# Channel-major PSUM layout for a depthwise convolution on TensorE

**Profile.** How to read it: one execution, slowest core, us unless ns; L and a number is a source line. 1 busy time by engine, 2 the same in 40 slices (tenths; PEclk the granted TensorE clock), 3 DMA queues, 4 the chain that set the end, 5 groups by cost and what they waited for, 6 DMA issues and landing times.

```text
span 635.0 us, 26356 instructions; the slowest of 8 cores (623.0 to 635.0 us)
## 1 busy us (share of the span) xinstructions
PE 544.1 (86%) x12117; PEld 414.4 (65%) x12117; DVE 351.8 (55%) x542; ACT 278.3 (44%) x419; POOL 303.3 (48%) x203
## 2 busy tenths in 40 slices
PE   0789999899799999998899999899899999995453
PEld 0556767678667767788566777688577777783221
DVE  8786777642376666623556667413657766332321
ACT  2765666531375644512564455312565553115000
POOL 8344344424557666316476664315577563147000
PEclk9989999898999999999999999798999999897767
DMA  7932232212389999520799999420698976213569
GB/s 182 295 39 39 36 37 38 43 27 36 43 128 161 156 151 129 94 45 2 116 131 163 151 150 147 64 36 2 110 178 122 118 111 78 53 35 67 117 117 167
DMA packets 229885, 62.15 MB, mean 98 GB/s; under 512 B 225424, under 2 KB 229136, under 8 KB 229520
## 3 DMA queue, kind: packets, MB, share of 16 engines
q1 hardware_dynamic: 229776, 60.47, 61.7%
HBM read 14.05 MB, written 12.85 MB: 42 GB/s over the span
## 4 chain that ended last, share of the span: by engine, by line
PE 76%; DVE 7%; DMA 5%; SPq 5%; issue 3%; ACT 3%; POOL 0%; ACTq 0%; DVEq 0%; POOLq 0%
PE ps L492 20%; PE ps L548 15%; PE ps L578 14%; PE ps L505 12%; PE ps L597 10%; DMA O<-vc 4%; PE ps L521 3%; SPq L312 3%; ACT vc L717 2%; DVE bna L808 2%; DVE O L871 1%; SPq L317 1%; DMA PT<-ph 1%; PE ps L463 1%; ACT xf L678 1%
## 5 line engine op out<-in xcount | busy, mean ns | idle before, releaser
L492 PE MATMUL ps<-xn,wqk 128*128 128x392 f16 x768 | 147.0, 340 | 9.6 <-DVE taps L898 3.8
L492 PEld LDWEIGHTS ps<-xn,wqk 128*128 128x128 f16 x768 | 70.2, 98 | 66.4 <-issue 15.2
L597 PE MATMUL ps<-O,wp 128*128 128x392 f16 x384 | 81.9, 368 | 34.7 <-DMA O<-vc 33.9
L505 PEld LDWEIGHTS ps<-wv,xn 128*64 128x64 f16 x3072 | 88.0, 110 | 22.6 <-issue 19.5
L548 PE MATMUL ps<-vc,PT 64*64 64x64 f16 x3072 | 98.2, 235 | 4.1 <-issue 2.9
L505 PE MATMUL ps<-wv,xn 128*64 128x128 f16 x3072 | 98.1, 220 | 2.5 <-issue 2.5
L578 PE MATMUL ps<-vc,taps 128*128 128x64 f16 x1536 | 90.9, 251 | 9.1 <-DVE O L871 5.6
L393 POOL TENSOR_TENSOR Pn<-Pn,rs 128x784 f32<-128x784 f32 x32 | 48.0, 1501 | 105.0 <-DVE rs L862 105.0
L548 PEld LDWEIGHTS ps<-vc,PT 64*64 64x64 f16 x3072 | 92.4, 125 | 8.5 <-issue 4.8
L578 PEld LDWEIGHTS ps<-vc,taps 128*128 128x128 f16 x1536 | 89.0, 127 | 11.4 <-DVE O L871 6.2
L597 PEld LDWEIGHTS ps<-O,wp 128*128 128x128 f16 x384 | 37.6, 104 | 72.1 <-DMA O<-vc 30.3
(11 more groups left out here) (66 smaller groups left out, 538.1 us busy)
## 6 DMA issues: line engine op xcount, KB each, us to landing
out_x<-xb SPq DMA_DIRECT2D x64, 196.0 KB, 4.2
xb<-in_x SPq DMA_DIRECT2D x34, 196.0 KB, 5.1
xb<-in_x SPq DMA_DIRECT2D x2, 1568.0 KB, 16.0
xb<-in_x SPq DMA_DIRECT2D x2, 784.0 KB, 11.6
xb<-in_x SPq DMA_DIRECT2D x2, 588.0 KB, 8.2
PT<-ph SPq DMA_TRANSPOSE x64, 4.0
O<-vc SPq DMA_TRANSPOSE x64, 4.6
O<-in_w_qk_t SPq DMA_DIRECT2D x1, 512.0 KB, 6.1
```

The source lines that it names most:

```text
L492: m = nc.tensor.matmul(tokens(ps[:, QKB + g % 2, 0:ROW]), wqk[:, u, kc, h * P:(h + 1) * P], xn[:, v, r % 2, kc, :, 0:T], start=(n == 0 and ...
L505: m = nc.tensor.matmul(ps[DH * e:DH * (e + 1), VB + b, j % WB * CP:(j % WB + 1) * CP], xn[:, u, r % 2, kc, j], wv[:, v, kc, e], start=(n = ...
L597: m = nc.tensor.matmul(tokens(ps[:, bank + ob, 0:ROW]), wp[:, u, e, ob * P:(ob + 1) * P], xc_t(r)[:, v, :, DH * e:DH * e + T], start=(n == ...
```

**Old kernel.**

| | before |
|---|---|
| time, median of 3 runs | 636.33 us (634.86 to 638.38) |
| profiled execution, its own time | 637.01 us |
| its span on the slowest core (core 0) | 635.0 us |
| spans of the 8 cores | 623.0 to 635.0 us |
| mean granted TensorE clock, core 0 | 0.951 |
| TensorE matmul busy | 544.1 us, 86% |
| VectorE, GpSimd, ScalarE busy | 351.8, 303.3, 278.3 us |
| convolution's matmuls (L578), busy | 90.9 us for 1536 |

**Reference program.**

```python
xw = ...                                      # batch norm, then windows of 49 tokens
q, k = split(einsum('oc,bchw->bohw', w_qk, xw))
v = einsum('oc,bchw->bohw', w_v, xw)
x_spa = softmax(q @ k.T * scale) @ v          # 4 heads of 64, inside a window
c3, c5, c7 = _depthwise(v, w_conv3), _depthwise(v, w_conv5), _depthwise(v, w_conv7)   # inside a window
xc = x_spa * attn_w + c3 * c3_w + c5 * c5_w + c7 * c7_w + v
out = x + einsum('oc,bchw->bohw', w_proj, windows_to_image(xc))
```

**Change tried.** The convolution's matmul writes channel c of a bank to 64 neighbouring floats, where it wrote every eighth float from c on. The two engines that take a bank out read it as windows by channels through `conv_bank`, so their reads now step by 64 floats from channel to channel; what they write keeps its order. `v_parts` is written for more than one group of four windows to a bank; with four windows in a bank it names the same addresses as before.

```diff
         def v_parts(u, r, b):
-            x0 = (r * N2 + b * WB) // YW
-            return (vq[:, u, x0], ps[:, VB + b].rearrange("p (y c) -> p c y", y=YW))
+            x0, n = (r * N2 + b * WB) // YW, WB // YW
+            return (vq[:, u, x0:x0 + n], ps[:, VB + b].rearrange("p (x y c) -> p x c y", x=n, y=YW))

         def conv_bank(n):
-            return (ps[:, CONVB[n]].rearrange("p (w c) -> p w c", c=CB), O_all[:, :, n * CB:(n + 1) * CB])
+            return (ps[:, CONVB[n]].rearrange("p (c w) -> p w c", c=CB), O_all[:, :, n * CB:(n + 1) * CB])
...
                             at = (u * CP + cp) * TAPW
-                            to = ps[:, bank].rearrange("p (x y c) -> p x y c", y=YW, c=CB)[:, :, :, c]
+                            to = ps[:, bank, c * NW:(c + 1) * NW].rearrange("p (x y) -> p x y", y=YW)
                             m = nc.tensor.matmul(to, taps[:, at:at + P], vq[:, v, :, cp],
                                                  start=(m8 == 0), stop=(m8 == NP - 1))
...
-                nc.scalar.mul(tmp[:, m % 2], ps[:, CONVB[n]], 1.0 / (UP * UP_OUT)).then_inc(conv_act, 1)
+                nc.scalar.mul(tmp[:, m % 2].rearrange("p (w c) -> p w c", c=CB), conv_bank(n)[0],
+                              1.0 / (UP * UP_OUT)).then_inc(conv_act, 1)
```

**Outcome.** Change in run time: -2.7%.

| | before | after |
|---|---|---|
| time, median of 4 runs each | 635.6 us (634.58 to 638.38) | 617.95 us (617.4 to 621.6) |
| ratio after / before, 95% interval | | 0.9728 [0.9678, 0.9777] |
| spans of the 8 cores, profiled execution | 623.0 to 635.0 us | 604.9 to 615.4 us |
| convolution's matmuls (L578), busy | 90.9 us | 53.4 us |
| mean granted TensorE clock, slowest core | 0.951 (core 0) | 0.921 (core 4) |

The change makes the kernel 2.7% faster, 17.65 us between the medians. In some executions of these kernels the cores of one die are granted a lower clock and take some per cent longer; every ratio here leaves those out, and where the profiled execution was one, its views are those of core 0, on the other die.

The account below looks back on a forecast made before the run. The prediction took the convolution stages to be bounded by TensorE. Its terms, 0 us for the load and matmul pairs and 0 us for the evictions, summed to no change: 636 us, range 622 to 639.5 us.

Parts of the forecast that it names:

- The step that failed: Convolution's pairs of weight load and matmul: paced by loading 128 stationary columns, which output order doesn't touch; 0 us.
- the weight-load reading: Convolution: 136 cycles a pair lies just over the stationary operand's 128 columns, so loading them sets the pace; 0 us.
- The argument from half the clock: Convolution: 11 or 12 matmuls per microsecond at half clock against 22, so the pace is TensorE's own cycles.
- the two readings: Convolution's pair: paced by loading 128 stationary columns (0 us), or by strided writes at two cycles a column (623 us).
- 0.58 for no change: Whole kernel: the chance given to a time within 0.5% of before, forecast 636 us.
- The rival on the fast side: Convolution: strided writes pace the pair, which falls to 30 ns; 13 us over four images, 623 us; faster: 0.32.
- The first half: Fast rival's term, each image's convolution: only four banks ahead of P's split and transposes gain in full, 2.6 us.
- The second half: Fast rival's term, each image's convolution: GpSimd's eight adds take about 10.1 us against TensorE's 10.89, freeing 0.8 us.
- the bound by GpSimd: Convolution's second half: GpSimd's eight adds, about 10.1 us, limit the fast rival's gain there to 0.8 us.
- The evictions: Convolution's 64 PSUM evictions: the new 256-byte read step should cost nothing, 0 us.
- the way to slower: Evictions double; mostly hidden under TensorE, but each image's last is waited for: 0.7 us four times, 639 us; slower: 0.10.

**Why the prediction was wrong.**

**The main cause of the gain** is the order in which the convolution's matmul writes PSUM. With a channel's values on every eighth float, a pair of weight load and matmul took 56.7 ns; with neighbouring floats it takes 30.4 ns, and the 1536 matmuls' busy time falls from 90.9 to 53.4 us. With the old writes alone put back the ratio to the kernel before was 0.9959 [0.9893, 1.0024], and 192 pairs took 10.89 us as before; with the old reads alone put back it was 0.9664 [0.9534, 0.9794], and 192 pairs took 5.85 us.

**The step that failed: the pair was read as paced by loading its 128 stationary columns, so 0 us.** The 136 cycles of a pair (56.7 ns at 2.4 GHz) lay near 128 columns of stationary and near twice 64 columns of moving operand, and the weight-load reading was taken. The changed kernel loads the same 128 columns every 30.4 ns, 73 cycles, so a load can't have been what took 136. The difference, 63 cycles, is one more cycle for each of the 64 columns: by this estimate two cycles a column where the writes stand alone, one where they come in pairs. The argument from half the clock (half as many matmuls a microsecond, so a number of TensorE's own cycles) was true, but told the two readings apart in no way. In the changed kernel, too, 19 matmuls begin in a microsecond at half the granted clock and 34 at full, where it was 9 and 18 before: the cost of a lone write about doubles at half the clock, so it is counted in TensorE's cycles as well.

What could have settled the choice is a row of a weight load as wide under another kind of write; the trace had none with so short a moving operand, so 0.58 for no change was too much. The Trainium skill's "TensorE: Matmul & The Clock Gate", section "LDWEIGHTS (loading the stationary operand)", gives about the number of columns over 1.2 in nanoseconds, which would be 107 ns for 128 columns. As the spacing of such loads the traces disagree with it: they follow one another every 30.4 ns (the record of one lasts 103 ns in the mean; they overlap), and the measurement decides.

**The rival on the fast side had the mechanism right:** the pair is paced by its strided writes, at two cycles a column, and falls to about 30 ns. Its sum, 13 us and 623 us (its terms give 13.6), fell short of the measured 17.65 us between the medians. The convolution of an image runs in two halves of eight banks, with the last row's attention between them, and the rival had a term for each; both can be set against the traces, image by image, as means of the eight cores. The first half, sized 2.6 us because the last row's P (the softmax weights, transposed by DMA) is waited for, came out about right: from the first convolution matmul to the last row's attention it takes 2.7, 2.0, 2.7 and 2.3 us less (in the last image of the slowest cores 8.51 against 10.82), and TensorE then waits 2.0 to 3.2 us for P's transposes. The second half, sized 0.8 us because GpSimd's eight adds take 10.1 us against TensorE's 10.89, was too small in all four: up to what follows it, it takes 3.8, 3.8, 5.0 and 1.8 us less. The sum also had the rest of the kernel at nothing, which takes 5.8 us longer; that this error runs against the other is luck.

In the first three images the next image's scores wait for ScalarE's last copy into `tmp`, and with two buffers that copy needs only the first six adds. These rows are the start of the second half and the scores that follow the second and the third image, kernel before, core 0 (start us, us, line, and the idle time before):

```profile
290.18 10.89 PE L578 MATMUL ps<-vc,taps 128*128 128x64 f16 x192 [1.39 <-DVE O L871]
301.98 0.96 PE L521 MATMUL ps<-k,q 64*64 64x49 f16 x96 [0.90 <-issue]
...
432.07 12.52 PE L578 MATMUL ps<-vc,taps 128*128 128x64 f16 x192 [1.39 <-DVE O L871]
445.49 0.96 PE L521 MATMUL ps<-k,q 64*64 64x49 f16 x96 [0.90 <-issue]
```

And of the changed kernel, core 4:

```profile
285.08 8.03 PE L578 MATMUL ps<-vc,taps 128*128 128x64 f16 x192 [1.39 <-DVE O L872]
294.00 0.98 PE L521 MATMUL ps<-k,q 64*64 64x49 f16 x96 [0.90 <-ACT tmp L711]
...
420.14 7.16 PE L578 MATMUL ps<-vc,taps 128*128 128x64 f16 x192 [1.39 <-DVE O L872]
428.49 0.96 PE L521 MATMUL ps<-k,q 64*64 64x49 f16 x96 [1.18 <-ACT tmp L711]
```

From one to the other it is 11.80 and 13.42 us before, 8.92 and 8.35 us after: 2.9 and 5.1 us less (with the clock in both: the 12.52 and the 8.03 us are stretches that run in part at half of it). Only in the last image, where the projection follows at once and needs every add, does the bound by GpSimd hold: 18.83 us from the second half's start to the projection before, 17.24 us after, 1.6 us less. That is still twice 0.8: before, the eighth add waited 1.38 us for ScalarE's last copy and ended 11.54 us after the half's start, later than the 10.89 us of TensorE; in the changed kernel it ends 10.04 us after it.

**How 37.5 us of TensorE's work become 18.** Taken from the traces of all eight cores, as means: the four convolution stages (first convolution matmul to the first matmul of what follows the last) take 128.7 us before and 104.7 us after, 24.1 us less. TensorE's busy time in them falls by 36.7 us (the 37.5 us are between the two slowest cores), and its idle time grows by 12.6: 10.2 us for P's transposes, 2.4 us at the stages' ends. The half clock of the second halves is inside these numbers. The rest of the kernel takes 500.3 us before and 506.1 after, 5.8 us more. Of that, 3.7 us are idle time, most of it waits for `O`'s transposes, which aren't ready sooner by as much as TensorE comes sooner. The other 2.0 us are busy time, all of it in the same 384 matmuls of the projection (80.8 us before, 82.8 after), at a lower mean clock. Core 4, the stretch with the first image's convolution and one that begins in the last's, busy time by windows, before:

```profile
136.00:166.00 30.00, 27.03 (x497) 25.39 (x492) 8.54 (x14) 6.53 (x11) 12.42 (x10) 1.00 0.13 19
...
544.00:577.00 33.00, 23.88 (x468) 23.44 (x465) 8.28 (x12) 12.44 (x17) 16.48 (x12) 0.94 0.20 39
```

and after (the columns are us, then busy us of PE, PEld, DVE, ACT and POOL with counts, PEclk, DMA share, GB/s):

```profile
136.00:166.00 30.00, 22.22 (x650) 19.70 (x646) 10.76 (x15) 9.74 (x15) 14.64 (x11) 0.89 0.21 28
...
544.00:577.00 33.00, 15.37 (x247) 11.16 (x242) 11.17 (x16) 11.26 (x14) 18.42 (x12) 0.71 0.32 61
```

The windows are fixed times, so the second holds more of the idle tail after the change; but in both, TensorE works less and is granted a lower clock. One projection shows what that costs. Core 4, the first projection among the third image's rows, before and after:

```profile
311.90 2.21 PE L597 MATMUL ps<-O,wp 128*128 128x392 f16 x12 [2.59 <-DMA O<-vc]
```

```profile
303.39 3.85 PE L597 MATMUL ps<-O,wp 128*128 128x392 f16 x12 [3.46 <-DMA O<-vc]
```

After a wait of 3.46 us in place of 2.59, the same 12 matmuls take 3.85 us in place of 2.21; the mean granted clock is 0.79 over the 8 us from 302 us on, and 1.00 over those from 311 us on in the kernel before.

**The evictions were judged rightly at 0 us:** 598 ns on ScalarE before and after, 688 and 687 ns on VectorE, as the v copies' step of 512 bytes had suggested. So the way to slower, a doubled eviction and 639 us, didn't come about.

**What to carry to other kernels.**

Lay a matmul's output out so that neighbouring columns land on neighbouring floats of PSUM, and let the evicting engine turn the order: here, with 64 columns, the turned reads were free, and the lone writes cost a second cycle a column (no other width was run). When two readings of a pace give the same number of cycles, no scaling with the clock tells them apart; give both nearly the same chance, or look for a row in which only one of them changes. And before sizing a gain by a chain of another engine, see which link of the chain the next stage really waits for: here six adds, not eight, in three images of four. Where a faster engine comes to wait, look at its clock behind the wait as well: here the projection's unchanged matmuls took 82.8 us in place of 80.8.

**What the runs showed of the hardware.**

The convolution's matmuls keep their full pace when their columns reach PSUM in pairs of neighbouring floats. Steps of 8 and of 32 bytes both gave 10.89 us for 192 pairs of load and matmul; runs of two floats with jumps of 64 bytes gave 5.85 us, as one contiguous run did (5.84 and 5.85 us). The Trainium skill's "SBUF — State Buffer", section "Door 1: The DMA port swizzle", puts PSUM's line at 8 bytes, two floats, and says that any non-contiguous pattern slows matmuls significantly. The runs agree on the 8 bytes. On the second part the measurement decides otherwise: a pattern in runs of two floats isn't contiguous, and ran at full pace.

ScalarE's and VectorE's reads of PSUM show nothing of the kind: ScalarE took 598 ns for 512 floats front to back and 598 ns at a step of 256 bytes, VectorE 688 and 687 ns.

A stationary operand of 128 columns was loaded every 30.4 ns, with 64 moving columns to each.

The granted clock fell to half behind short waits. In the changed kernel TensorE waits 2.0 to 3.2 us for P, runs 3.0 us of attention, waits 1.39 us more, and then 31 of 32 second halves run in part at 0.50; in the kernel before the first of these waits is missing (at most 0.15 us), and it is 17 of 32.
